# A graph-attention kernel: the head is ordered anew, the split of h goes by roots of a0, and statistics are spread

**Trace summary.** How to read it: one execution, slowest core, us unless ns; L and a number is a source line. 1 busy time by engine, 2 the same in 40 slices (tenths; PEclk the granted TensorE clock), 3 DMA queues, 4 the chain that set the end, 5 groups by cost and what they waited for, 6 DMA issues and landing times.

```text
span 259.4 us, 5160 instructions
## 1 busy us (share of the span) xinstructions
PE 227.4 (88%) x1714; PEld 209.4 (81%) x1714; DVE 211.6 (82%) x531; ACT 153.4 (59%) x250; POOL 135.5 (52%) x186
## 2 busy tenths in 40 slices
PE   7785449999898999899989999899999999999960
PEld 7763239988787899788988899789988899999960
DVE  3758676978898889987998899889898789779771
ACT  1857853575885676875686587667685566162000
POOL 3589399116475556555747647555635374502500
PEclk9999558999999999999999999999999999999996
DMA  5999989999577649964999779994997472300211
GB/s 162 387 267 168 252 291 337 311 248 310 114 184 216 219 146 317 256 202 165 240 310 233 193 128 180 258 238 145 253 223 208 163 178 45 101 3 0 81 33 57
DMA packets 60813, 50.71 MB, mean 195 GB/s; under 512 B 36208, under 2 KB 52592, under 8 KB 60784
## 3 DMA queue, kind: packets, MB, share of 16 engines
q1 hardware_dynamic: 60784, 50.35, 77.3%
HBM read 37.75 MB, written 4.19 MB: 162 GB/s over the span
## 4 chain that ended last, share of the span: by engine, by line
PE 48%; DVE 28%; DMA 8%; issue 7%; ACT 3%; SPq 2%; POOL 2%; DVEq 0%
PE acc L584 26%; PE scores L547 10%; PE left L563 8%; DVE e_sb L835 7%; DMA adj_sb<-in_adj 6%; DVE pm L876 5%; DVE pm L871 5%; DVE odd L882 3%; DVE stats L813 3%; ACT below L715 2%; DMA w_t<-w 2%; PE acc L578 2%; PE turn L521 2%; DVE hT_lo L823 2%; POOL w L398 2%
## 5 line engine op out<-in xcount | busy, mean ns | idle before, releaser
L584 PE MATMUL acc<-h_sb,pm 128*128 128x129 f32 x1024 | 125.6, 276 | 1.6 <-DVE pm L876 1.3
L584 PEld LDWEIGHTS acc<-h_sb,pm 128*128 128x128 f32 x1024 | 119.8, 192 | 4.0 <-issue 4.0
L715 ACT ACTIVATE below<-scores 128x512 f32<-128x512 f32 x68 | 40.5, 597 | 60.1 <-PE scores L547 58.6
L398 POOL TENSOR_SCALAR w<-adj_sb 128x1024 int8<-128x1024 uint32 x44 | 45.9, 1047 | 45.3 <-DVE pm L871 35.3
L835 DVE CUSTOM_DVE_ANT_0 e_sb<-scores,below 128x512 f32<-128x512 f32 x68 | 46.4, 685 | 24.6 <-ACT below L715 24.4
L871 DVE TENSOR_TENSOR pm<-w_t,e_sb 128x1024 f32<-128x1024 int8 (+3 forms) x64 | 56.6, 886 | 3.4 <-ACT e_sb L720 1.7
L720 ACT ACTIVATE e_sb<-e_sb,neg_shift 128x1024 f32<-128x1024 f32 (+1 forms) x40 | 42.0, 1057 | 10.7 <-DVE neg_shift L853 10.7
L547 PE MATMUL scores<-hT_hi,haT_lo 128*128 128x512 f32 (+3 forms) x90 | 36.5, 406 | 8.8 <-DVE row_max L835 4.9
L876 DVE TENSOR_TENSOR pm<-w_t,left 128x128 f32<-128x128 int8 (+6 forms) x56 | 38.1, 681 | 2.7 <-PE left L563 2.5
L563 PE MATMUL left<-ident,e_sb 128*128 128x128 f32 x224 | 34.3, 276 | 6.6 <-DVE pm L876 6.4
L563 PEld LDWEIGHTS left<-ident,e_sb 128*128 128x128 f32 x224 | 26.1, 141 | 13.9 <-issue 11.4
(11 more groups left out here) (81 smaller groups left out, 220.4 us busy)
## 6 DMA issues: line engine op xcount, KB each, us to landing
adj_sb<-in_adj SPq DMA_DIRECT2D x32, 1024.0 KB, 6.0
x_sb<-in_x SPq DMA_DIRECT2D x7, 512.0 KB, 5.5
out<-o_sb SPq DMA_DIRECT2D x7, 512.0 KB, 3.2
w_t<-w SPq DMA_TRANSPOSE x64, 5.3
x_sb<-in_x SPq DMA_DIRECT2D x2, 256.0 KB, 3.2
out<-o_sb SPq DMA_DIRECT2D x2, 192.0 KB, 2.0
out<-o_sb SPq DMA_DIRECT2D x1, 128.0 KB, 1.8
a_col<-in_L_gnn_a SPq DMA_DIRECT2D x4, 0.5 KB, 6.2
```

The costliest lines, as they stand in the source:

```text
L398: eng.tensor_scalar(codes_of, adj_of, 1.0, 0.0, ALU.mult, ALU.add).then_inc(packed, 1)
L584: return eng.matmul(acc_block(i), pm[:, n % PS, i * P:(i + 1) * P], h_sb[:, n // T % HS, n % T, 0:D + 1], start=False, stop=(n % T == T - ...
L715: nc.scalar.activation(below[:, i % RS], score_bank(i), ACT.Relu, scale=SLOPE - 1.0).then_inc(below_ready, 1)
```

**Old kernel.**

| | us |
|---|---|
| median of 3 executions (lowest, highest) | 258.79 (258.1, 259.46) |
| the profiled execution | 261.18 |
| its span in the trace | 259.4 |
| PE busy | 227.4 (88%) |
| DVE busy | 211.6 (82%) |
| ACT busy | 153.4 (59%) |
| POOL busy | 135.5 (52%) |
| from 110 to 140: PE, DVE, ACT, POOL busy | 28.64, 26.35, 19.84, 18.00 |
| from 25 to 40: PE busy, of 15 | 7.47, at a granted clock of 0.50 to 0.68 |

**Task.**

```python
h = maximum(layernorm(x), 0)
e = leaky_relu(einsum('bid,bjd->bij', h * a0, h), 0.2)   # e1, e2, e3 likewise with a1, a2, a3
alpha = where(adj == 1, e, -9e15)                        # 2, 3, 4 take e1, e2, e3
out = x + softmax(alpha) @ h
```

**Patch.**

- `root_a` = |a0|^0.5 and `sign_a` = +1 or -1: h turned is scaled by the root, and the other factor is the same times the sign. `haT_lo` becomes a plain product of `hT_lo` and the sign: on DVE for batches 0 and 1, on ScalarE from batch 2 on. A new semaphore `split` frees the PSUM bank when `hT_lo` is written.
- The fourth adjacency pair of batch 0 has a buffer of its own (in the third buffer of `e_sb`); all four pairs are loaded at once, and the eight turns follow with no load between them. The later loads come behind them.
- Batch 0's first two exponentials come ahead of batch 1's normalisation, and its first right product ahead of batch 1's split. The loop begins at step 10 in place of 8; batch 1's pieces come in steps 10 to 15, two in each of steps 11 to 13. `at_step` no longer puts batch 0 one step ahead.
- The statistics of the second four tiles are made two and two, in two steps.
- The order of the first two of three score passes is swapped.

```diff
+    FIRST = T + 2
+    SECOND_PIECES = {10: (0,), 11: (1, 2), 12: (3, 4), 13: (5, 6), 14: (7,), 15: (8,)}
     def pieces(s):
         c, r = s // T, s % T
+        if c == 1:
+            return [PIECES + k for k in SECOND_PIECES.get(s, ())]
         return [c * PIECES + k for k in ((0, 1) if r == 0 else (r + 1,))]
     def at_step(s, lag):
-        if 0 <= s - lag + 1 < T:
-            return s - lag + 1
-        return s - lag if T <= s - lag < G else None
+        return s - lag if 0 <= s - lag < G else None
+    def ring(u):
+        return u if u < HT - 1 else u - 1
...
+        first_adj = e_sb[:, 2, 0:2 * N].bitcast(I32).rearrange("p (a n) -> p a n", a=2)
+        SECOND_TURN = (turn[:, :], scores[:, 0])
...
 # SyncE
                 def load_adj(u):
-                    if u >= ADJ_SLOTS:
-                        await_packs(2 * (u - ADJ_SLOTS) + 1)
-                    slot = u % ADJ_SLOTS
                     b, t = 2 * u // T, 2 * u % T
+                    if u == HT - 1:
+                        eng.dma_start(first_adj, adj_v[b, :, t:t + 2, :]).then_inc(first_adj_loaded, 16)
+                        return
+                    slot = ring(u) % ADJ_SLOTS
+                    if ring(u) >= ADJ_SLOTS:
+                        last = ring(u) - ADJ_SLOTS
+                        await_packs(2 * (last if last < HT - 1 else last + 1) + 1)
...
-                for u in range(ADJ_SLOTS):
+                for u in range(HT):
                     load_adj(u)
-                load_adj(ADJ_SLOTS)
                 for g in range(T):
                     turn_codes(g)
-                    if g == 1:
-                        load_x(2)
-                    if g == 3:
-                        load_adj(ADJ_SLOTS + 1)
-                load_adj(ADJ_SLOTS + 2)
-                load_x(3)
...
-                for u in range(ADJ_SLOTS + 3, T):
+                load_x(2)
+                for u in range(HT, T - 1):
                     load_adj(u)
                 for s in range(T, LAST):
                     if s < G:
                         turn_codes(s)
-                    if s % 2 and (s + 7) // 2 < G // 2:
-                        load_adj((s + 7) // 2)
-                    if s in (10, 14):
-                        load_x({10: 4, 14: 5}[s])
+                    if s % 2 and (s + 5) // 2 < G // 2:
+                        load_adj((s + 5) // 2)
+                    if s in (9, 15, 18):
+                        load_x({9: 3, 15: 4, 18: 5}[s])
...
 # GpSimd
+                eng.wait_ge(abs_ready, 1)
+                eng.tensor_tensor(root_a[:, :], abs_a[:, :], half_col[:, :], ALU.pow).then_inc(root_ready, 1)
                 for g in (0, 1):
                     pack(g)
-                for half in range(2):
-                    norm_factors(1, half, mv_ready, moments_ready, rstd_ready, shift_ready)
-                for g in range(2, T):
+                halve_rows(0)
+                for g in (2, 3):
                     pack(g)
-                halve_rows(0)
+                norm_factors(1, 0, mv_ready, moments_ready, rstd_ready, shift_ready)
+                for g in range(4, T):
+                    pack(g)
+                norm_factors(1, 1, mv_ready, moments_ready, rstd_ready, shift_ready)
                 sum_rows(0)
                 round_sum(0)
+                for half in range(2):
+                    norm_factors(2, half, mv_ready, moments_ready, rstd_ready, shift_ready)
                 pack(T)
-                norm_factors(2, 0, mv_ready, moments_ready, rstd_ready, shift_ready)
                 pack(T + 1)
...
 # TensorE
-                        for n, (lhs, rhs) in enumerate(((haT_lo, hT_hi), (haT_hi, hT_lo), (haT_hi, hT_hi))):
+                        for n, (lhs, rhs) in enumerate(((haT_hi, hT_lo), (haT_lo, hT_hi), (haT_hi, hT_hi))):
...
+                spread_max(0)
                 turn_h(1, 0)
-                spread_max(0)
                 turn_h(1, 1)
-                for s in range(T, LAST):
+                add_seed(0)
+                for s in range(FIRST, LAST):
...
 # ScalarE
-                    nc.scalar.copy(hT_hi[:, c % 2, cols], bank).then_inc(hi_ready, 1)
+                    nc.scalar.activation(hT_hi[:, c % 2, cols], bank, ACT.Copy, scale=root_a[:, 0:1]).then_inc(hi_ready, 1)
                     eng.wait_ge(hi_ready, c * 4 + 2 * half + 1)
                     nc.scalar.activation(haT_hi[:, c % 2, cols], hT_hi[:, c % 2, cols].bitcast(F32), ACT.Copy,
-                                         scale=a_col[:, 0:1]).then_inc(hi_ready, 1)
+                                         scale=sign_a[:, 0:1]).then_inc(hi_ready, 1)
+                def sign_lo(c, half):
+                    cols = slice(half * HALF, (half + 1) * HALF)
+                    eng.wait_ge(split, c * 2 + half + 1)
+                    nc.scalar.activation(haT_lo[:, c % 2, cols], hT_lo[:, c % 2, cols].bitcast(F32), ACT.Copy,
+                                         scale=sign_a[:, 0:1]).then_inc(lo_ready, 1)
...
-                normalise(1, (0, 1))
                 for i in range(PIECES):
                     below_zero(i)
-                normalise(1, range(2, T))
                 exponential(0, 0)
+                exponential(0, 1)
+                normalise(1, range(T))
                 for half in range(2):
-                    round_hT(1, half, FIRST_TURN[half])
+                    round_hT(1, half, SECOND_TURN[half])
...
+                    if r in (6, 7) and c + 1 < B:
+                        sign_lo(c + 1, r - 6)
...
-                    if c == 1 and r in (0, 1):
-                        normalise(2, (2 * r, 2 * r + 1))
-                    if r in (3, 4) and c + 1 < B:
+                    if c == 1 and r in (2, 3):
+                        normalise(2, range((r - 2) * HT, (r - 1) * HT))
+                    if c > 1 and r in (3, 4) and c + 1 < B:
                         normalise(c + 1, (2 * r - 2, 2 * r - 1))
...
 # VectorE
-                    eng.tensor_tensor(hT_lo[:, c % 2, cols], bank, hT_hi[:, c % 2, cols].bitcast(F32), ALU.subtract)
+                    eng.scalar_tensor_tensor(hT_lo[:, c % 2, cols], bank, root_a[:, 0:1], hT_hi[:, c % 2, cols].bitcast(F32),
+                                             op0=ALU.mult, op1=ALU.subtract).then_inc(split, 1)
+                def sign_lo(c, half):
...
-                    eng.scalar_tensor_tensor(haT_lo[:, c % 2, cols], bank, a_col[:, 0:1], haT_hi[:, c % 2, cols].bitcast(F32),
-                                             op0=ALU.mult, op1=ALU.subtract).then_inc(lo_ready, 1)
+                    eng.tensor_scalar(haT_lo[:, c % 2, cols], hT_lo[:, c % 2, cols].bitcast(F32), sign_a[:, 0:1], None,
+                                      ALU.mult).then_inc(lo_ready, 1)
...
+                right_part(0)
                 for half in range(2):
-                    split_hT(1, half, FIRST_TURN[half])
+                    split_hT(1, half, SECOND_TURN[half])
+                    sign_lo(1, half)
                 eng.wait_ge(x_loaded[2], 16)
                 statistics(2, range(0, HT))
-                right_part(0)
-                statistics(2, range(HT, T))
-                for s in range(T, LAST):
+                for s in range(FIRST, LAST):
...
+                    if s == FIRST:
+                        statistics(2, range(HT, T))
-                    if r == 1 and c + 2 < B:
+                    if r - 3 * (c == 1) == 1 and c + 2 < B:
                         eng.wait_ge(x_loaded[(c + 2) % XS], 16 * ((c + 2) // XS + 1))
                         statistics(c + 2, range(0, HT))
-                    if r == 2 and c + 2 < B:
-                        statistics(c + 2, range(HT, T))
+                    if r - 2 * (c == 1) == 3 and c + 2 < B:
+                        statistics(c + 2, range(HT, HT + 2))
+                    if r - 2 * (c == 1) == 5 and c + 2 < B:
+                        statistics(c + 2, range(HT + 2, T))
```

More of the change, by code:

```diff
@@ L126, in build @@
         h_sb = sb("h_sb", [P, HS, T, W])
+        half_col = sb("half_col", [P, 1])
+        root_a = sb("root_a", [P, 1])
+        sign_a = sb("sign_a", [P, 1])
         hT_hi = sb("hT_hi", [P, 2, N], F32R)
@@ L184, in build @@
         adj_loaded = [sem(f"adj_loaded{i}") for i in range(ADJ_SLOTS)]
+        first_adj_loaded = sem("first_adj_loaded")
         stored = sem("stored")
@@ L197, in build @@
         abs_ready = sem("abs_ready")
+        sign_ready = sem("sign_ready")
+        root_ready = sem("root_ready")
+        split = sem("split")
         wide_ready = sem("wide_ready")
@@ L282, in score_bank, with adj_tile, await_adj @@
             return FIRST_SCORES[i % 4] if i < PIECES else scores[:, i % 2]
+        def adj_tile(g):
+            if g // 2 == HT - 1:
+                return first_adj[:, g % 2]
+            return adj_sb[:, ring(g // 2) % ADJ_SLOTS, g % 2]
+        def await_adj(eng, g):
+            if g // 2 == HT - 1:
+                eng.wait_ge(first_adj_loaded, 16)
+            else:
```

(110 more changed lines are left out.)

**After the run.** The kernel now needs 0.95% more time.

The changed kernel takes 261.94 us (median of 7, 260.36 to 262.15) against 259.0 for the kernel before (median of 7, the three times shown above among them). The ratio is 1.0095, 95% interval 1.0068 to 1.0123: slower by about 1%, where 253.6 and a gain of 2% were forecast.

A forecast was written before the change was run, and what follows sets the result against it. The prediction took PE to starve in the head and DVE's chain to carry the repeating batches, PE's 1.3 idle per 30 capping their gain. 258.8 - 1.6 (head) - 3.6 (six batches) = 253.6, range 249.5 to 258.

The forecast's parts named there:

- The head's start: Head: last code landing near 29, then two exponentials and eight normalisations end last; first aggregation near 35.3, 4.5 earlier.
- The work still owed: Head: two score pieces formerly done by the first aggregation are still owed, 0.7 each, leaving about 3.1 net.
- The wait for the late pair: Head: batch 1's last adjacency pair is asked for later, behind packs awaiting the third batch's statistics; 1.5 charged.
- the strongest way to slower: ScalarE stalls some 5 on the late pair, head loses 3, batches gain nothing: 262; chance of slower 0.10.
- The repeating batches: Six batches: haT_lo leaves DVE for ScalarE and second-half statistics are split; 0.6 gained in each, -3.6.

**Why the prediction was wrong.**

The main cause of the slower time (1% in the medians) is two loads asked for too late in the head. Counting batches from 0, GpSimd was given batch 2's norm factors ahead of its packs of tiles 8 and 9. It stood 7.58 for DVE's statistics in front of them, and SyncE asks for batch 1's last adjacency pair and batch 3's x only behind those packs, at 43.0 and 43.6. ScalarE then waited 6.07 for the pair and DVE 4.07 for the x, both with work behind them that was ready before the wait ended, and a hole of 10.3 lay between TensorE's fourth and fifth aggregation, the adding up of one row tile's product with h (3.5 before). With these two packs moved ahead, and nothing else, the kernel took 256.72 in place of 261.94 and the 10.3 became 4.7; with that x alone asked for early it took 258.4 and 6.2.

- **The head's start: right in direction, too small.** I expected the codes near 29 and the first aggregation at 35.3 in place of 39.78 (39.58 in TensorE's timeline). The codes came at 25.59 and the aggregation at 32.44, 2.9 before I expected it; about 2 of that is the shift for which ScalarE's exponentials wait, which I put near 25.6 and which was there at 23.7. That exponentials and normalisation would end last in place of the codes was right: ScalarE is busy with them from 23.7 to 29.0.
- **The work still owed: this term was mis-sized.** I charged two score pieces at 0.7 each, their price on TensorE, which was not the engine that set these steps. A lead of 7.1 at the first aggregation was 0.8 at the fourth, so 6.4 went where I had charged 1.4. In that stretch DVE now makes five pieces of the new batch where before it made two, and three looks (tests of the codes for other values than 0 and 1) where before it made one, the last two of them at 2.96 together (1.40 for the same two before, where GpSimd stood idle beside them): three pieces of 0.69 and 2.96 are 5.0. ScalarE's wait of 3.00 for batch 2's normalisation factors lies in this stretch too. With the packs moved ahead and batch 2's normalisation one step later, which takes that wait out, these three steps still took 14.1 (33.03 to 47.12) against 9.1 before. DVE was busy in 13.95 of the 14.1 and went from one step to the next without idle time; before, it was busy in 7.0 of the 9.1. That kernel took 255.04, against 256.72 with the packs moved alone. The early start moved this work later rather than removing it.
- **The wait for the late pair: the step that failed.** I charged 1.5 for ScalarE at that pair and did not see DVE's wait for the x at all, though the load's new place stood in the diff. The hole was 6.8 longer than before, and 5.6 of that went when the two packs were moved ahead; the time fell by 5.2. So a head that I had summed to 1.6 shorter was 2.5 longer, from trace to trace. I had named a 5 us stall of ScalarE at that pair, and 262, as the strongest way to slower, with a chance of 0.10. That is the time that came, but by luck in part: the x had the larger share of the hole, and the batches, which were to gain nothing in that case, gained 2.0.
- **TensorE's clock was not in the sum.** From 50 to 55, in the hole, TensorE was busy 0.36 of 5, and its first work behind it, until 58, ran at a granted clock of 0.50. Four of its turns took 1.09 there, and 0.63 at a clock of 1.00 in the kernels with the packs moved or the x asked for early.
- **The repeating batches: the mechanism fits, but half of it was given back.** I took 0.6 for each of six, for work that leaves DVE. DVE's share of the chain of waits did fall, from 28% to 15%; no run took the moved `haT_lo` and the split statistics apart. Where no pair was late by more than 0.5 a batch fell from 28.01 to 27.54. But the change also asks for each pair two steps later, a line of the diff that I priced only for the head, and ScalarE's packs waited 2.22 and 2.50 in the two batches of 28.25 and 28.54. Over all batches 2.0 was gained. With the pairs asked for two steps earlier as well as the two packs moved, it was 3.9, next to my 3.6, though in no even shares: 0.5 in each of three batches, about 1.2 in each of two, and nothing in the last. But the head was then 1.4 longer, and the end time, 257.42, no better than with the packs moved alone.

What stays open: why the head is 1.4 longer with the earlier pairs. Some 0.6 of it is DVE's wait for batch 3's x, asked for 5.9 later behind one more pair; the rest no run took apart. The two traces, before and after, differ by only 0.6 in span where the medians differ by 2.9, so the 2.5 and the 2.0 are rough; the causes above are sized within single traces and by the times of the edited kernels.

**What to carry to other kernels.**

When a change reorders one in-order engine, follow what that order releases on the others: a few small operations ahead of a pack, which wait for another engine, moved two DMA requests by 7 us and cost more than the new head had won. Price work that is put off on the engine that is busy in the steps it is put into, not on the engine whose name it carries. And read every changed load as a time of asking: the moment at which its reader will stand in front of it, less the time to landing that the profile shows.

**What the runs showed of the hardware.**

A 0.5 MB load took 7.10 from issue to landing at 43.6, with a 1 MB pair asked for 0.6 ahead of it; the page's median for such loads is 5.6. In the head one operation of DVE was much slower than usual: two looks took 2.96 at 42.03 where one takes 0.686 in the median, while GpSimd packed and added. In the trace of before the same two looks run while GpSimd stands idle (48.17 to 55.78), and take 1.40:

```profile
48.62 1.40 DVE L882 SCALAR_TENSOR_TENSOR odd<-w_t,odd 128x512 int32<-128x512 int32 x2
```

In both traces each look with GpSimd idle beside it takes about 0.7, and two looks beside one of GpSimd's products for the output (`o_sb`) take 2.25. In the section "1. Specifications" of the Trainium skill's page "GPSIMD Engine Reference" GpSimd's interfaces to the buffer memory are "Shared with VectorE"; the lengthened looks agree with it, but this is read from traces: no run here moved GpSimd's work away from them.

ScalarE did nothing for 6.07 in front of its pack, though the scores of the two pieces behind it were finished 2.1 and 1.4 before the wait ended. The section "Per-engine timelines" of the Trainium skill's page "Perfetto Trace Analysis" calls ScalarE, DVE and GpSimd strict FIFO; the 6.07 on ScalarE agrees with it.
